# A fused two-layer attention and MLP kernel: two bank pairs in turn for the first maxima and the last pair, scaling on GpSimd, three x2 buffers, another static order

### What does this kernel compute?

```python
# x, ctx: (16, 128, 256); the mask is all ones; _layernorm is over the last axis (256)
x = x + tanh(g_xattn[0]) * L0_xattn(_layernorm(x), ctx, mask, mask, Wq, bq, Wk, bk, Wv, bv)
x = x + tanh(g_ffn[0])   * L0_ffn(_layernorm(x), w_r, b_r, w1, b1, w2, b2)
x = x + tanh(g_xattn[1]) * L1_xattn(_layernorm(x), ctx, ctx, gamma)
x = x + tanh(g_ffn[1])   * L1_ffn(_layernorm(x), lut, gate_idx, up_idx, down_idx)

# L0_xattn: projections of 128 channels, 16 heads of 8, softmax over 256 keys
q = einsum('oc,bct->bot', Wq, target) + bq[None, :, None]      # k, v likewise from source
dot = einsum('bhdt,bhds->bhts', q, k) / sqrt(8)
dot = mask * dot - (1.0 - mask) * 1e6
out = einsum('bhts,bhds->bhdt', softmax(dot) * mask, v)
# L0_ffn: the half of the 128 rows with the highest router score goes through gelu(x @ w1 + b1) @ w2 + b2
_, idx = top_k(einsum('bld,d->bl', x, w_r) + b_r, 64)
# L1_xattn: 8 heads of 16, no projections, softmax(q k / sqrt(16)) v * gamma
# L1_ffn: weights are looked up, lut of 16 values
gate = einsum('bsh,oh->bso', x, lut[gate_idx])                 # 256 -> 688, up likewise
h = silu(gate) * up
return einsum('bso,ho->bsh', h, lut[down_idx])                 # 688 -> 256
```

### What was edited?

For the maxima of pair 0 in layer 0 and for maxima and exponentials of pair 7 in layer 1, steps take `mxp` and `exq` in turn. The last pair's chunks of the second MLP take `pg` and `pf` in turn. The scaling half of the normalisations 0, 2 and 3 moves from VectorE to GpSimd (normalisation 1 stays). `x2` gets a third buffer, in which `idx16` lies during the lookup. All five static lists are others; the sequence of pairs and layers (FLOW) is the same, now written out. In the TensorE list the `lut` steps are spread over a longer part: the last one stood before `max1.0` and now stands before `pick.1`.

```diff
-AHEAD = 2
-FLOW = [s for p in range(NP + AHEAD) for s in ((0, p), (1, p - AHEAD)) if 0 <= s[1] < NP]
+FLOW = [(0, 0), (0, 1), (0, 2), (1, 0), (0, 3), (1, 1), (0, 4), (1, 2), (0, 5), (1, 3), (0, 6), (1, 4), (0, 7), (1, 5), (1, 6), (1, 7)]
...
 ORDER = {
...
     "pe": """
-        query0.0.0-1 key0.0.0-1 lut.0.0-3 value0.0.0-1 lut.0.4-10 query0.1.0-1 lut.0.11-14 key0.1.0-1 lut.0.15 value0.1.0-1 lut.0.16-17 max0.0
-        lut.0.18-19 max0.0.1 lut.0.20-21 max0.0.2 lut.0.22-23 max0.0.3 lut.0.24-25 max0.0.4 lut.0.26-27 max0.0.5 lut.0.28-29 max0.0.6 lut.0.30-31
-        max0.0.7 lut.0.32-34 max0.0.8 lut.0.35-37 max0.0.9 lut.0.38-40 max0.0.10 lut.0.41-43 max0.0.11 lut.0.44-46 max0.0.12 lut.0.47-48 max0.0.13
...
-        lut.0.136-137 exp0.1.12 pv0.1.5 lut.0.138 exp0.1.13 lut.0.139-140 exp0.1.14 pv0.1.6 lut.0.141 exp0.1.15 lut.0.142-143 pv0.1.7 max1.0.0-6
-        key0.3.0-1 max1.0.7 value0.3.0-1 turnmax0.2 values1.0 turnmax1.0 rank.1 query0.4.0-1 pick.1 exp0.2 up2.1.0-1 exp0.2.1 up2.1.2-3 pv0.2 exp0.2.2
...
-        down3.4.11 down2.7.0-3 max1.6.4-5 down2.7.4-7 max1.6.6 spread.7.0-1 max1.6.7 turnmax1.6 turn3.5 values1.7 up3.5 exp1.6 up3.5.1 exp1.6.1
-        up3.5.2 exp1.6.2 up3.5.3 pv1.6 exp1.6.3 up3.5.4-5 exp1.6.4 max1.7 pv1.6.1 up3.5.6 exp1.6.5 max1.7.1 up3.5.7 exp1.6.6 pv1.6.2 max1.7.2 up3.5.8
-        exp1.6.7 up3.5.9 max1.7.3 pv1.6.3 max1.7.4 up3.5.10-11 max1.7.5-6 down3.5.0-2 max1.7.7 down3.5.3-5 turnmax1.7 down3.5.6-11 exp1.7.0-2 pv1.7
-        turn3.6 exp1.7.3 up3.6 exp1.7.4 up3.6.1 pv1.7.1 exp1.7.5 up3.6.2-3 exp1.7.6 pv1.7.2 up3.6.4 exp1.7.7 up3.6.5 pv1.7.3 up3.6.6-11 down3.6.0-11
-        turn3.7 up3.7.0-11 down3.7.0-11""",
...
+        query0.0.0-1 key0.0.0-1 value0.0.0-1 lut.0.0-10 query0.1.0-1 lut.0.11-14 key0.1.0-1 lut.0.15 value0.1.0-1 lut.0.16-17 max0.0.0-1 lut.0.18-19
+        max0.0.2-5 lut.0.20 max0.0.6-7 lut.0.21 max0.0.8-11 lut.0.22 max0.0.12 lut.0.23 max0.0.13-15 turnmax0.0 lut.0.24-29 exp0.0 lut.0.30-31
+        query0.2 exp0.0.1 lut.0.32-36 exp0.0.2 pv0.0 query0.2.1 lut.0.37 exp0.0.3 lut.0.38-40 exp0.0.4 lut.0.41-43 exp0.0.5 lut.0.44 pv0.0.1 exp0.0.6
+        lut.0.45-47 exp0.0.7 pv0.0.2 lut.0.48 exp0.0.8 lut.0.49 pv0.0.3 exp0.0.9 lut.0.50-51 exp0.0.10 lut.0.52-53 exp0.0.11 lut.0.54 pv0.0.4
...
+        pv0.1.6-7 max1.0 lut.0.117-118 max1.0.1 lut.0.119-120 max1.0.2 lut.0.121-123 max1.0.3 lut.0.124-125 max1.0.4 lut.0.126-127 max1.0.5 lut.0.128
+        key0.3.0-1 max1.0.6 lut.0.129-131 max1.0.7 value0.3.0-1 lut.0.132-136 turnmax0.2 lut.0.137-139 rank.1 lut.0.140 values1.0 lut.0.141-143 pick.1
+        turnmax1.0 exp0.2 up2.1.0-2 exp0.2.1 up2.1.3 exp0.2.2 up2.1.4-6 exp0.2.3 up2.1.7 pv0.2 exp0.2.4 query0.4.0-1 down2.1 exp0.2.5 pv0.2.1
+        down2.1.1-2 exp0.2.6 down2.1.3-5 exp0.2.7 down2.1.6-7 exp0.2.8 spread.1.0-1 pv0.2.2-3 exp0.2.9-11 pv0.2.4 exp0.2.12 pv0.2.5 exp0.2.13-15
...
+        down3.4.0-2 max1.6.5 down3.4.3-5 max1.6.6 down2.7.0-3 max1.6.7 down2.7.4-7 turnmax1.6 spread.7.0-1 down3.4.6-11 exp1.6 values1.7 exp1.6.1-2
+        pv1.6 turn3.5 exp1.6.3 up3.5.0-1 exp1.6.4-5 up3.5.2-3 exp1.6.6 pv1.6.1 up3.5.4-5 exp1.6.7 max1.7 pv1.6.2 max1.7.1 up3.5.6 max1.7.2 up3.5.7
+        max1.7.3 pv1.6.3 max1.7.4 up3.5.8 max1.7.5 up3.5.9 max1.7.6-7 up3.5.10-11 turnmax1.7 down3.5.0-8 exp1.7 down3.5.9-11 exp1.7.1-4 pv1.7.0-1
...
-        idx16 = sb("idx16", [128, 2, 512], BF16)
-        x2 = [sb(f"x2{s}", [128, NB, T]) for s in range(2)]
+        x2 = [sb(f"x2{s}", [128, NB, T]) for s in range(3)]
+
+        idx16 = x2[2][:, :, :].bitcast(BF16)
...
+        def up_bank(p, c):
+
+            return (pg, pf)[c % 2 if p == NP - 1 else 0]
+
+        def max_banks(i, p, k):
+
+            return (mxp, exq)[k % 2 if (i, p) in ((0, 0), (1, NP - 1)) else 0]
+
+        def exp_banks(i, p, k):
+            return (exq, mxp)[k % 2 if (i, p) == (1, NP - 1) else 0]
...
             def max_banks_free(i, p, k):
-                before = earlier(i, p, WIDE[i] * k, 3 - WIDE[i], UNITS)
-                if before:
+                w = WIDE[i]
+                if (i, p) == (0, 0):
+                    if k >= 2:
+                        pe.wait_ge(maxima_ready[0], k - 1)
+                elif (i, p) == (1, NP - 1) and k > 0:
+                    if k == 1:
+                        pe.wait_ge(probs_ready[1], L1.U // w * p)
+                    else:
+                        pe.wait_ge(maxima_ready[1], L1.U // w * p + k - 1)
+                else:
+                    before = earlier(i, p, w * k, 3 - w, UNITS)
                     pe.wait_ge(maxima_ready[before[0]], taken(*before))
 
             def exp_banks_free(i, p, k):
-                before = earlier(i, p, WIDE[i] * k, 3 - WIDE[i], UNITS)
-                if before:
-                    pe.wait_ge(probs_ready[before[0]], taken(*before))
+                w = WIDE[i]
+                if (i, p) == (1, NP - 1) and k > 0:
+                    if k >= 2:
+                        pe.wait_ge(probs_ready[1], L1.U // w * p + k - 1)
+                else:
+                    before = earlier(i, p, w * k, 3 - w, UNITS)
+                    if before:
+                        pe.wait_ge(probs_ready[before[0]], taken(*before))
 
             def max_scores(i, p, u, s):
...
                     if k == 0:
                         pe.wait_ge(x3_taken, p + 1)
+                    elif k % 2 == 0 and p < NP - 1:
+                        pe.wait_ge(silu_ready, OC * p + c)
+                    elif k == 2:
+                        pe.wait_ge(mlp0_added, NP)
                     elif k % 2 == 0:
-                        pe.wait_ge(silu_ready, OC * p + c)
+                        pe.wait_ge(silu_ready, OC * p + c - 1)
                     w, o = ((wg, 0), (wu, T))[k % 2]
                     for d in range(2):
-                        last = mm(pg[0:OM[c], o:o + T], w[:, d, 128 * c:128 * c + OM[c]], xT[:, d, :],
+                        last = mm(up_bank(p, c)[0:OM[c], o:o + T], w[:, d, 128 * c:128 * c + OM[c]], xT[:, d, :],
                                   start=d == 0, stop=d == 1)
...
-                    nc.scalar.activation(th[0:OM[k], k % 2, :], pg[0:OM[k], 0:T], ACT.Tanh, scale=0.5).then_inc(silu_tanh, 1)
+                    nc.scalar.activation(th[0:OM[k], k % 2, :], up_bank(p, k)[0:OM[k], 0:T], ACT.Tanh, scale=0.5).then_inc(silu_tanh, 1)
...
-                elif name == "scale0":
-                    if p > 0:
-                        dve.wait_ge(q_projected, 2 * p)
-                    scale(0, xin[p % 3], xn0, p)
                 elif name == "stats2":
                     if k == 0:
                         dve.wait_ge(mlp0_added, p + 1)
-                    stats(2, x2[p % 2], p, k)
-                elif name == "scale2":
-                    dve.wait_ge(tokens_picked, p + 1)
-                    if p > 0:
-                        dve.wait_ge(q_split[1], 2 * p)
-                    scale(2, x2[p % 2], xnm, p)
+                    stats(2, x2[p % 3], p, k)
                 elif name == "stats3":
                     if k == 0:
                         dve.wait_ge(attention_added[1], p + 1)
                     stats(3, x3, p, k)
-                elif name == "scale3":
-                    if p > 0:
-                        dve.wait_ge(stored, 16 * p)
-                    else:
-                        for set_rows in rows_set[0] + rows_set[1]:
-                            dve.wait_ge(set_rows, 32)
...
                 elif name == "add2":
                     dve.wait_ge(kept_spread, p + 1)
-                    if p == 1:
+                    if p in (1, 2):
                         dve.wait_ge(index_masks_used, MASKS)
-                    if p >= 2:
-                        dve.wait_ge(attention_added[1], p - 1)
-                    nc.vector.scalar_tensor_tensor(out=x2[p % 2][:, :, :], in0=pf[:, :].rearrange("p (b t) -> p b t", b=NB),
+                    if p >= 3:
+                        dve.wait_ge(attention_added[1], p - 2)
+                    nc.vector.scalar_tensor_tensor(out=x2[p % 3][:, :, :], in0=pf[:, :].rearrange("p (b t) -> p b t", b=NB),
                                                    scalar=tg[:, 1:2], in1=x1[:, :, :],
...
+            def scale(i, x, xn, p):
+                pool.wait_ge(norm_steps[i], 8 * p + 6)
+                for b in range(NB):
+                    nc.gpsimd.tensor_scalar(xn[:, b, :], x[:, b, :], mv[i][:, b, 0:1], rstd[i][:, b:b + 1],
+                                            ALU.subtract, ALU.mult).then_inc(norm_steps[i], 1)
...
+                elif name == "scale0":
+                    if p > 0:
+                        pool.wait_ge(q_projected, 2 * p)
+                    scale(0, xin[p % 3], xn0, p)
+                elif name == "scale2":
+                    pool.wait_ge(tokens_picked, p + 1)
+                    if p > 0:
+                        pool.wait_ge(q_split[1], 2 * p)
+                    scale(2, x2[p % 3], xnm, p)
+                elif name == "scale3":
+                    if p > 0:
```

(90 more changed lines are left out.)

169 lines of the change are left out of this document (48 added, 121 removed).

### Where does the old version spend its time?

One profiled execution on the slowest core, in us unless ns is written; L12 is line 12 of the kernel. 1 busy time (PEld: TensorE's weight loads), 2 busy tenths in 40 slices (PEclk: granted clock), 3 DMA queues, 4 the chain that ended last, 5 costly groups with the idle time before them and its releaser, 6 DMA issues.

```text
span 821.0 us, 12469 instructions
## 1 busy us (share of the span) xinstructions
PE 648.6 (79%) x4823; PEld 384.3 (47%) x4840; DVE 495.9 (60%) x954; ACT 303.2 (37%) x404; POOL 133.1 (16%) x144
## 2 busy tenths in 40 slices
PE   3899998965686658895889579868989987787755
PEld 1444444523442335453545355536555655444543
DVE  6797758756564657567763767477756465444221
ACT  1103622530254425442455145614556641233200
POOL 5300012111211122112210321022101211100000
PEclk9999999995595859896899779987999999799989
DMA  6883545242714253335316540653154242111100
GB/s 193 276 241 88 102 122 189 75 152 84 212 53 166 84 177 129 120 130 181 125 39 211 162 155 27 203 146 141 46 173 140 76 144 93 47 72 42 53 13 14
DMA packets 63018, 100.48 MB, mean 122 GB/s; under 512 B 10464, under 2 KB 20704, under 8 KB 62960
## 3 DMA queue, kind: packets, MB, share of 16 engines
q1 hardware_dynamic: 62960, 99.68, 39.1%
HBM read 56.02 MB, written 42.86 MB: 120 GB/s over the span
## 4 chain that ended last, share of the span: by engine, by line
PE 47%; DMA 16%; DVE 13%; issue 10%; SPq 5%; ACT 5%; POOL 4%; POOLq 0%; DVEq 0%; ACTq 0%
PE pg L616 18%; PE pv L616 8%; PE pf L616 7%; PE mxp L616 7%; DMA Dc<-recips 5%; DVE mx L1034 5%; ACT P L886 3%; PE exq L616 3%; DMA k_rows<-khl 2%; DMA recips<-Dn 2%; DMA mden<-in_mrow 2%; SPq L545 2%; SPq L570 2%; DMA outputs<-OG 2%; DMA QT<-orows 1%
## 5 line engine op out<-in xcount | busy, mean ns | idle before, releaser
L1034 DVE TENSOR_REDUCE mx<-mxp 128x4 f32<-128x1024 f32 x192 | 234.8, 1223 | 116.5 <-PE mxp L616 113.7
L886 ACT ACTIVATE P<-exq 128x1024 f32<-128x1024 f32 x192 | 196.6, 1024 | 178.0 <-PE exq L616 175.0
L616 PE MATMUL mxp<-KT,QT 26*128 26x256 f32 (+1 forms) x768 | 106.0, 357 | 50.6 <-DVE mx L1034 32.5
L616 PEld LDWEIGHTS mxp<-KT,QT 26*128 26x128 f32 (+1 forms) x768 | 64.5, 206 | 121.8 <-DVE mx L1034 66.1
L616 PE MATMUL pv<-P,V 128*16 128x256 f32 (+1 forms) x1536 | 111.6, 413 | 11.3 <-ACT P L886 10.9
L616 PE MATMUL exq<-QT,KT 28*128 28x256 f32 (+1 forms) x768 | 104.3, 351 | 10.1 <-ACT P L886 8.3
L616 PEld LDWEIGHTS exq<-QT,KT 28*128 28x128 f32 (+1 forms) x768 | 63.7, 203 | 34.2 <-issue 19.9
L1149 DVE SCALAR_TENSOR_TENSOR arena<-arena,pg 128x256 f32<-128x256 f32 (+1 forms) x48 | 20.0, 417 | 87.1 <-ACT arena L920 87.1
L616 PE MATMUL pg<-V,arena 128*128 128x512 bf16 (+1 forms) x279 | 66.9, 370 | 3.0 <-DVE V L984 1.8
L616 PE MATMUL pg<-arena,wg 128*128 128x256 f32 (+1 forms) x192 | 58.3, 430 | 12.7 <-DVE arena L1153 11.7
L1182 POOL TENSOR_TENSOR rstd<-rstd,mhalf 128x2 f32<-128x2 f32 x32 | 23.0, 722 | 254.7 <-DVE rstd L940 254.7
(11 more groups left out here) (101 smaller groups left out, 705.7 us busy)
## 6 DMA issues: line engine op xcount, KB each, us to landing
QT<-q_rows SPq DMA_DIRECT2D x16, 1024.0 KB, 7.5
KT<-k_rows SPq DMA_DIRECT2D x16, 1024.0 KB, 6.7
q_rows<-qhl SPq DMA_DIRECT2D x48, 256.0 KB, 5.4
k_rows<-khl SPq DMA_DIRECT2D x48, 256.0 KB
outputs<-OG SPq DMA_DIRECT2D x48, 256.0 KB, 2.0
ctx<-in_ctx SPq DMA_DIRECT2D x16, 256.0 KB, 3.2
Oc<-outputs SPq DMA_DIRECT2D x16, 256.0 KB, 3.5
Dc<-recips SPq DMA_DIRECT2D x16, 256.0 KB, 3.2
```

Of the source, the lines that this page charges most:

```text
L616: return nc.tensor.matmul(o, l, r, start=start, stop=stop, skip_group_check=True)
L886: nc.scalar.activation(P[:, u % PR:u % PR + w, :].rearrange("p u t -> p (u t)"), exq[:, 512 * (u % 2):512 * (u % 2) + 512 * w], ACT.Exp, s ...
L1034: nc.vector.tensor_reduce(mx[i][:, b, :, c:c + 5:4].rearrange("p s u -> p u s"), mxp[:, :].rearrange("p (u s t) -> p u s t", u=2, s=2), AX ...
```

### How long did it take before?

| | before |
|---|---|
| median of 3 runs | 818.8 us (814.08 to 819.33) |
| profiled execution: own time, span | 822.82 us, 821.0 us |
| TensorE matmul busy | 648.6 us (79%) |
| VectorE busy | 495.9 us (60%) |
| ScalarE busy | 303.2 us (37%) |
| GpSimd busy | 133.1 us (16%) |
| mean granted TensorE clock | 0.881 |

### What was predicted before the run?

The kernel was taken as bound differently at start and end: TensorE idles once the lookup runs out, and last-MLP chunks wait for ScalarE and VectorE. Savings of 12 + 7 + 2 + 2 = 23 us turn 818.8 into 796 us, range 776 to 815.

### Did it help?

New time over old: 0.9554, so faster.

| | before | after |
|---|---|---|
| median | 819.07 us (4 runs, 814.08 to 826.19) | 783.16 us (4 runs, 778.86 to 787.09) |
| profiled execution: own time, span | 822.82, 821.0 us | 778.86, 777.1 us |
| TensorE matmul busy | 648.6 us | 639.4 us |
| VectorE busy | 495.9 us | 478.5 us |
| GpSimd busy | 133.1 us | 195.5 us |

The ratio is 0.9554 with a 95% interval of 0.9466 to 0.9643: the kernel is 4.5% faster. The profiled execution before took 3.8 us more than its median and the one after 4.3 us less, so the two spans lie 43.9 us apart where the medians show 35.9 us.

The account below looks back on a forecast made before the run.

Parts of the forecast that it names:

- The term for the start: Around layer 1's first maxima, from 160 to 200 us: about a fifth of the lookup fills TensorE's idle gaps, 12 us saved.
- those for the end: Last MLP and last attention pair, given second banks: 6.9 us (summed as 7) and 2 us saved.
- the one for GpSimd: Scaling moved from VectorE to GpSimd, 0.62 us for a whole pair's tile, and one engine hop fewer: 2 us saved.
- 6.9 us for the last MLP: Last MLP: two banks hide each chunk's 1.38 us wait for ScalarE and VectorE five times, 6.9 us saved.
- 2 us for the last attention pair: Last attention pair gets faster, but the previous pair's MLP must finish before the last sum: 2 us saved.
- The way to a slower kernel that the prediction named: Later lookup end and scaling queued on GpSimd, a microsecond or two in each of 16 stages: 832 us; slower chance 0.11.
- The other half of it: Lookup's later end holds back layer 1's first values and maxima, whose buffers and slots it uses; part of the 832 us case.

### Why was the prediction right in direction and range, and where its terms were off?

The prediction was 796 us, 23 us less; measured were 783.2 us, 36 us less than 819.1, inside its range of 776 to 815. The term for the start was half of what it should be, the stages behind had none, those for the end were small, and the one for GpSimd had the wrong sign; the errors partly cancel. That the time fell inside the range is in part luck: the middle of the kernel, where the traces show 11 to 16 us less, was not in the sum at all.

**The main cause is the new static order, together with the second bank pair of the first maxima.** With all parts of the change and the old order the kernel took 831.4 us, slower than before (ratio 1.014); with the new order 783.2 us. In the new order, with one bank pair for the first maxima, it took 802.0 us; in the old one a second pair leaves the first shift where it was (69.5 us against 69.7 in the traces). So the order is worth some 29 us even with one bank pair for the first maxima (831.4 to 802.0 us, the second pair of pair 7's maxima among it), and the second pair adds 18.9 us in the new order and nothing that the traces show in the old. With 6 lookup steps among the 16 reductions, two pairs let them follow each other every 1.13 us instead of 2.11; with 35 among them they are about 1.88 us apart with one pair or two.

**The start: 12 us were predicted.** The reading was that lookup steps can fill TensorE's idle time around layer 1's first maxima. That is what the trace shows: between the first residual sums (the ends of layer 0's attention) of pairs 0 and 1 TensorE is idle 4.6 of 72.8 us (before 17.4 of 78.6), 12.8 us less. That stage itself is only 5.8 us shorter, since 7.0 us more of matmuls run in it; they are gone from the stage before, and pair 0 reaches its sum 9.9 us earlier. The predicted sum stopped there, but the next stage is shorter too, 75.4 us for 83.2, with less idle time (16.3 us for 25.4) and a granted clock of 0.84 for 0.69. A trace places such times to some 6 us; the medians are firmer: the new order up to pair 2 alone, the old one behind it, took 809.8 us, 21.6 us less than the old order throughout. The term was worth nearly double.

**The middle: nothing was predicted, and this is the step that failed.** I counted the changed order only where the lookup stands, though all five lists changed throughout. The new order behind pair 2 makes up the 26.6 us between 809.8 and 783.2 us, together with the second bank pair of the last maxima. The traces of these two kernels put 19.1 us of it between the first sums of pairs 2 and 7 and 7.4 us between there and the last attention sum; those 7.4 us hang on the last pair's second bank pair, since the new order without it takes as long there as the old (125.3 and 125.4 us). From pair 2 to pair 7 the four traces with the new order there take 367.0 to 371.7 us, the four with the old one 382.7 to 386.1. The matmuls take as long, 306.7 and 307.6 us in two of them; idle time goes, 77.1 to 60.3 us, most of all the wait of TensorE for the router's scores, 11.5 to 1.3 us. Which step's move brings how much wasn't tried.

**The scaling on GpSimd: 2 us of gain predicted, a loss measured.** I took the time from a GpSimd copy of 128x512 with constants, 0.62 us. With scalars read per partition a 128x256 half takes 1.22 us and more, so a pair costs 2.4 us where VectorE needs 0.74 on the same path. The hop between engines that was to fall away is no gain either: behind the power on GpSimd the scaling starts after 0.11 us on VectorE and after 0.17 us on GpSimd. The Trainium skill's page "GPSIMD Engine Reference", section "Engine selection", says that operations of one input run at roughly line rate on GpSimd; here that holds for the copy with constants and not for this form, and the measurement decides. With the scaling back on VectorE the changed kernel took 777.1 us, 6 us less by the medians, with ratios whose intervals overlap; in the old order, where nothing was arranged around it, the move costs 22 us (831.4 against 809.2 us). The traces place it mostly between pair 7's first sum and the last attention sum: 118.0 against 109.8 us in the new order, 125.8 against 113.7 in the old. Relieving VectorE of some 23 us of work was worth nothing that these runs show.

**The end: 6.9 us for the last MLP, 2 us for the last attention pair.** The mechanism was right for the MLP and its size a little small: a chunk takes 1.73 us instead of 3.38, since the matmuls of the next chunk also overlap the tail of the last, 5 x 1.65 = 8.3 us, and the stretch behind the last attention sum falls from 33.4 to 25.1 us in the old order with the scaling on VectorE. With the scaling on GpSimd it takes 27.4 us there and 27.2 us in the changed kernel; 1.8 us of that is the longer path from the power to the transposes (3.36 for 1.60 us). In the new order the scaling on VectorE wins only 0.5 us (26.7 us): the first matmuls start earlier, but TensorE's granted clock stays 0.50, the level of 1.2 GHz, for one group of four more (1.91 us where the changed kernel's take 1.07). The last pair's second bank pair was counted with 2 us, since another MLP has to finish first. But matmuls of that MLP stand in TensorE's queue behind the pair's maxima and exponentials, and wait with them. With one bank pair each for the last pair's maxima and exponentials, in the new order, the stretch took 7.3 us more in the trace and the kernel 9.8 us more by the medians (792.9 us). Yet the stretch from pair 7's first sum to the last attention sum is no shorter than before, 118.0 and 116.5 us: with the scaling on VectorE it takes 109.8, so GpSimd's scaling takes that gain back.

The way to a slower kernel that the prediction named, scaling queued on GpSimd at a microsecond or two a stage, is real; the new order outweighs it. The other half of it, the lookup's later end holding back layer 1, doesn't show: layer 1's first sum comes at 287.1 us instead of 317.0. The third x2 buffer hardly works: for pairs 2 to 6 the sum into x2 still comes behind the layer-1 sum that would free the old buffer, and only for pair 7 ahead of it (664.56 and 668.39 us in the changed kernel's trace); it wasn't tried alone.

### What carries over to other kernels?

When a change comes with a new static order, price the whole order, not only the stretch where something is seen to move: here it was worth 48 us beside nearly the same parts, more than half of them behind the stretch that I looked at. The second bank pairs paid where a chain alternated between two engines and the order didn't fill the same gap with other work. Before elementwise work moves to another engine, look for a row of the same form there, with the same kind of scalar operand.
